# Attention with an MX-quantised gate: the quantiser, a sum fold and the relu move to other rounds

**Profiler page.** One profiled execution on the slowest core, in us unless ns is written; L12 is line 12 of the kernel. 1 busy time (PEld: TensorE's weight loads), 2 busy tenths in 40 slices (PEclk: granted clock), 3 DMA queues, 4 the chain that ended last, 5 costly groups with the idle time before them and its releaser, 6 DMA issues.

```text
span 1439.4 us, 26849 instructions
## 1 busy us (share of the span) xinstructions
PE 1324.5 (92%) x9694; PEld 742.6 (52%) x9694; DVE 1088.1 (76%) x2216; ACT 1007.3 (70%) x1319; POOL 1206.8 (84%) x567
## 2 busy tenths in 40 slices
PE   8999899988999999997999989998899999999898
PEld 5555445545554444554555544554454455555378
DVE  7778778876887878776778777887688777787624
ACT  5677777765777777775677777776676877777582
POOL 3789888986888888987898888998688899989946
PEclk9999999999999999999999999999999999999999
DMA  2111111211111211121221121121112111111474
GB/s 79 32 40 54 54 61 54 63 54 39 54 62 40 62 55 56 59 62 32 62 60 51 44 60 55 41 61 62 31 54 62 32 41 47 47 46 26 163 259 134
DMA packets 110656, 88.19 MB, mean 61 GB/s; under 512 B 70462, under 2 KB 84542, under 8 KB 110524
## 3 DMA queue, kind: packets, MB, share of 16 engines
q1 hardware_dynamic: 110524, 86.48, 19.8%
HBM read 70.19 MB, written 16.25 MB: 60 GB/s over the span
## 4 chain that ended last, share of the span: by engine, by line
POOL 29%; PE 22%; DVE 19%; issue 16%; ACT 11%; POOLq 0%; ACTq 0%; DVEq 0%
POOL prob_sum L1081 28%; DVE probs L1274 8%; DVE att L1225 7%; PE scores L615 7%; PE acc L710 4%; ACT probs L923 4%; ACT att L909 2%; PE extra L496 2%; PE peaks L598 2%; PE peaks L576 2%; ACT extra L850 2%; PE scores L790 2%; PE scores L622 1%; DVE extra L1170 1%; DVE quant_tmp L1171 1%
## 5 line engine op out<-in xcount | busy, mean ns | idle before, releaser
L1081 POOL TENSOR_TENSOR prob_sum<-prob_sum,probs 128x1024 f32<-128x1024 f32 x384 | 918.5, 2392 | 122.1 <-ACT probs L923 87.4
L1274 DVE TENSOR_TENSOR probs<-scores,max_rep 128x1024 f32<-128x1024 f32 x348 | 423.6, 1218 | 101.6 <-PE scores L615 76.1
L710 PE MATMUL acc<-probs,vals 128*64 128x512 f32 x2048 | 494.7, 604 | 0.0
L923 ACT ACTIVATE probs<-probs 128x1024 f32<-128x1024 f32 x348 | 368.6, 1061 | 143.0 <-DVE probs L1274 142.8
L1225 DVE CUSTOM_DVE_ANT_0 att<-peaks,att 128x512 f32<-128x512 f32 x492 | 318.5, 684 | 38.2 <-PE peaks L576 38.2
L909 ACT ACTIVATE att<-peaks 128x1024 f32<-128x1024 f32 x246 | 251.2, 1021 | 83.5 <-PE peaks L598 83.2
L615 PE MATMUL scores<-q_hi,k_hi 64*128 64x512 f32 x1024 | 260.1, 401 | 4.8 <-DVE probs L1274 4.8
L923 ACT ACTIVATE probs<-scores 128x1024 f32<-128x1024 f32 x164 | 168.0, 1024 | 133.0 <-PE scores L622 126.4
L615 PE MATMUL scores<-q_lo,k_hi 64*128 64x512 f32 x1024 | 253.7, 394 | 0.0
L615 PE MATMUL scores<-q_hi,k_lo 64*128 64x512 f32 x1024 | 253.7, 393 | 0.0
L710 PEld LDWEIGHTS acc<-probs,vals 128*64 128x64 f32 x2048 | 128.6, 137 | 213.9 <-issue 198.8
(11 more groups left out here) (186 smaller groups left out, 1541.0 us busy)
## 6 DMA issues: line engine op xcount, KB each, us to landing
max_rep<-max_scratch SPq DMA_DIRECT2D x63, 512.0 KB, 3.9
inv_sum<-inv_scratch SPq DMA_DIRECT2D x128, 128.0 KB, 2.9
att_scratch<-att SPq DMA_DIRECT2D x48, 256.0 KB, 2.3
probs<-att_scratch SPq DMA_DIRECT2D x8, 512.0 KB, 4.4
max_scratch<-turned SPq DMA_DIRECT2D x252, 1.0 KB
split_back<-att_scratch SPq DMA_DIRECT2D x6, 512.0 KB, 5.0
sums<-sum_scratch SPq DMA_DIRECT2D x128, 8.0 KB, 2.1
max_rows<-max_scratch SPq DMA_DIRECT2D x126, 2.0 KB
```

The source lines that it names most:

```text
L710: last = mm(acc[own[h], :], vals[(s // 2) % 2][:, j, own[h]], probs[j][:, h, :], start=(k == 0), stop=(k == KT - 1), tile_position=col[h])
L923: sa.activation(probs[j][:, :, :], src[:, :, :], ACT.Exp, scale=DH ** -0.5).then_inc(probs_ready, 1)
L1081: gp.tensor_tensor(prob_sum[s % 2][:, :, :], before[:, :, :], probs[order(s)[j]][:, :, :], ALU.add).then_inc(probs_summed, 1)
L1274: v.tensor_tensor(probs[j][:, :, :], scores[j % 2][:, :, :], max_rep[s % 2][:, :, :], ALU.subtract).then_inc(subtracted, 1)
```

**Timings so far.**

| what | value |
|---|---|
| median of three runs | 1448.2 us (1444.67 to 1448.22) |
| the profiled execution | 1441.19 us |
| its span | 1439.4 us |
| busy share PE / DVE / ACT / POOL | 92% / 76% / 70% / 84% |
| granted TensorE clock, mean | 0.991 |
| one GpSimd addition of two tiles (384 of them), mean | 2392 ns |
| one exp of a tile already subtracted, mean | 1061 ns |
| one subtraction of maxima, mean | 1218 ns |

**Reference program.**

```python
xn = layernorm(x)
Q, K, V = (xn @ W for W in (Wq, Wk, Wv))          # 1024 wide, 16 heads of 64
attn = softmax(Q K^T / 8)                         # per batch and head, 1024 x 1024
s = xn + gelu(attn V) @ Wpost
# MX quantisation: blocks of 32 along the row, scale = max|block| / 7.5,
# values rounded to the fp6 e2m3 grid, then multiplied back by the scale
g = silu(mxq(xn) @ mxq(weight).T + bias)
out = x + s * g
```

**Modification.** In odd steps of all pairs but the first and three others (`quant_first`), the quantiser runs whole in round 0, where it stood spread over rounds 1 to 3; the turned tile, its weight product and the addition of the bias move from rounds 0 and 1 to rounds 1 and 2. The fold of an odd step moves from round 0 to round 2 (round 1 in the last step). On ScalarE the copy of V in round 0 goes behind the relu, and in even steps the exp of tile 1 is deferred into round 1, behind that round's relu and the copy of the accumulator.

```diff
+    def turns_now(n):
+        return n % HP == HP - 2 and n // HP + 1 < B
+
+    def quant_first(n):
+        return n > 0 and not turns_now(n)
...
         if half == 1:
-            if r == 0 and n > 0:
+            if r == 0 and quant_first(n):
+                before.append(("quant", n))
+            if r == (1 if quant_first(n) else 0) and n > 0:
                 before.append(("turn_x", n - 1))
                 behind.append(("ffn", n - 1))
...
-            if r == 1:
+            if r == 1 and not quant_first(n):
                 behind.append(("quant", n))
...
     def deferred(s, r):
-        return s % 2 == 0 and 0 < r < 3 and by_vector(s, 2 * r) and by_vector(s, 2 * r + 1)
+        return s % 2 == 0 and r < 3 and by_vector(s, 2 * r) and by_vector(s, 2 * r + 1)
...
# ScalarE
                 for r in range(4):
-                    if r == 0 and ahead and half == 1:
-                        copy_v(("v", n + 1, 1 if n > 0 else 0))
                     if s == 0:
                         copy_peaks(r, *fills(r)[0])
                     if paired(s, r) is not None:
                         rectify(*paired(s, r))
+                    if r == 0 and ahead and half == 1:
+                        copy_v(("v", n + 1, 1 if n > 0 else 0))
+                    if r == 0 and half == 1 and quant_first(n):
+                        unscale(n)
                     if r == 1 and s > 0:
                         copy_acc(s - 1)
                     if r > 0 and deferred(s, r - 1):
...
-                    if half == 1 and r == 0 and n > 0:
+                    if half == 1 and r == (1 if quant_first(n) else 0) and n > 0:
                         copy_square(("turn_x", n - 1), quant_T)
...
-                    if half == 1 and r == 1:
+                    if half == 1 and r == 1 and not quant_first(n):
                         unscale(n)
...
# VectorE
-                    if half == 1 and r == 3:
+                    if half == 1 and r == 3 and not quant_first(n):
                         quantise_tile(n, 3)
...
                     elif at is not None:
                         reduce_pair(*at)
-                    if half == 1 and r == 1 and n > 0:
+                    if half == 1 and r == 0 and quant_first(n):
+                        for part in range(4):
+                            quantise_tile(n, part)
+                    if half == 1 and r == (2 if quant_first(n) else 1) and n > 0:
                         gate_argument(n - 1)
-                    if half == 1 and r == 2:
+                    if half == 1 and r == 2 and not quant_first(n):
                         quantise_tile(n, 1)
...
-                    if half == 1 and r in (1, 2):
+                    if half == 1 and r in (1, 2) and not quant_first(n):
                         quantise_tile(n, 2 * r - 2)
...
-                    if s > 0 and (half, r) in ((0, 3), (1, 0)):
+                    if s > 0 and r == (3 if half == 0 else 2 if s < NS - 1 else 1):
                         fold_sums(s - 1)
```

More of the change, by code:

```diff
@@ L51, in extras @@
                 behind.append(("v", 1, 1))
-            turned_now = n % HP == HP - 2 and n // HP + 1 < B
-            if r == 1 and turned_now:
+            if r == 1 and turns_now(n):
                 before.append(("x", n // HP + 1, 0))
-            if r == 3 and turned_now:
+            if r == 3 and turns_now(n):
                 behind.append(("x", n // HP + 1, 1))
-            if r == 1:
+            if r == 1 and not quant_first(n):
                 behind.append(("quant", n))
```

**After the run.** Run time went down by 3.7%.

The changed kernel takes 1392.6 us (1390.4 to 1395.7), against 1447.6 us before: a ratio of 0.9625, 95% interval 0.9599 to 0.9652, or 55 us less. The profiled execution has a span of 1388.1 us.

A forecast was written before the change was run, and what follows sets the result against it. A loop through GpSimd's additions and the fold was taken to hold each pair; 0.9 us from the odd step and the even step's gain made about 1.4 us, over 28 pairs about 38 us: 1410 us, range 1392 to 1436.

The forecast's parts named there:

- The loop through GpSimd: Steady pair: GpSimd's last even-step addition releases the fold (VectorE idles 2.0 us), leading back to GpSimd's additions; the change cuts it.
- The odd step: Rounds 1 to 3 of odd steps: less work and waiting with the quantiser early, put at 0.9 us a pair.
- The even step: ScalarE in even steps: the relu, going ahead of an exp of about 1 us, brings scores forward by perhaps 0.6 us.
- The cap of 1.9 us: Steady pair of 40.4 us: the 1.9 us that TensorE leaves idle caps the gain, forecast at about 1.4 us.
- The risks: Odd round 1: turned tile stalls TensorE, or deferred exp starts GpSimd late; 0.3 us a pair lost, 1456 us; slower 0.07.

**Why the prediction was right in direction and short in size.**

The forecast was 1410 us, 38 us faster, with a range of 1392 to 1436; measured were 1392.6 us, 55 us faster. That it lies inside the range is luck: the edge is 0.6 us away, and two of the four runs (1390.4 and 1390.6 us) lie outside.

**The main cause.** Of the measured 55 us, 34 come from the early quantiser and the late fold together, and 20 from ScalarE's order. Added one after the other the parts give: quantiser alone 1436.1 us (10 us gained), quantiser and late fold 1412.9 us (23 us more), and ScalarE's order on top 1392.6 us (20 us more). The fold's move hangs on the quantiser: beside the early quantiser it gains 23 us, beside the spread one it loses 23 us (1469.7 us). ScalarE's order does not hang on either: it brings 20 to 22 us in each of three settings (from 1412.9 to 1392.6 us; from 1436.1 to 1415.4 us with the fold in round 0; from 1469.7 to 1447.7 us with the late fold beside the spread quantiser). ScalarE's order without the other two parts was not run.

**The loop through GpSimd, cut at the fold.** The forecast said that a loop holds the pair: GpSimd's last addition of an even step releases the fold, for which VectorE waits 2.0 us, and what follows starts GpSimd's additions again. In the chain that ended last GpSimd's share fell from 29% to 9%, so the loop is cut. But with only the fold moved that share fell to 7% while the kernel became 23 us slower, so cutting the loop is worth nothing by itself. With the quantiser still spread over rounds 1 to 3 the fold stood in front of its last operation, TensorE waited 1.84 us instead of 0.70 for the PSUM bank, and its granted clock fell (0.80 and 0.63 in two stretches of 3 us, 1.00 on either side). An estimate from steady pairs of that run with the lower clock (42.0 us) and without it (40.5 us) puts 17 of the 23 us on the clock. The forecast priced the parts together and does not say that the fold's move needs the other. The early quantiser does two things: it fills the fold's waiting time, 2.0 us, and the fold's place with its own 2.9 us, so that the subtraction of round 1 starts 2.34 us after that round's first product on TensorE, as before, and it clears the way on which the fold can go late.

**The odd step: 0.9 us a pair forecast.** Mis-sized: the 0.9 us was set, not added up from the savings listed for rounds 1 to 3. In steady pairs (those without layer norm or the turn of x) the term is twice as large: from fold to fold they fell from 40.39 to 38.58 us with quantiser and fold, 1.81 us. Of this 0.67 us came with the quantiser alone, about the 0.70 us that TensorE no longer waits in round 3, and 1.14 us with the fold behind it. Over all pairs it is 8.7 us in eight, 1.1 us a pair; the two parts are worth 34 us in the kernel, where 0.9 us in 28 pairs makes 25.

**The even step: relu before exp.** The forecast had the scores come forward by perhaps 0.6 us and counted 0.5 us a pair for it, 14 us in all, and nothing for the copy of V behind the relu. The two together measured 20 us, and most of it lies outside the steady pairs that the forecast was read from. The lengths of the eight pairs of one batch, in us from the fold of one odd step to the next, as the traces have them (the late fold shifts the bounds of a pair by two rounds in the last two columns):

| pairs | before | quantiser alone | quantiser and fold | all |
|---|---|---|---|---|
| three steady ones | 121.17 | 119.16 | 115.75 | 115.40 |
| the next before layer norm | 40.94 | 41.42 | 40.34 | 39.70 |
| two with layer norm of the next batch | 86.15 | 86.45 | 85.38 | 81.75 |
| two around the turn of x | 93.01 | 91.04 | 91.08 | 88.03 |
| eight pairs | 341.27 | 338.07 | 332.55 | 324.88 |

In steady pairs the order on ScalarE brought 0.1 us each, not 0.5: TensorE's wait for this relu was only 0.33 us there. Of its 7.7 us in a batch, 6.7 lie in the four pairs with layer norm or with the turn of x. In the pairs with layer norm ScalarE has other work in its queue. With the old order TensorE waited 1.11, 1.49 and 0.93 us for relus of their even steps; with the new one the first two waits are gone and the third is 0.28 us. So the mechanism was right, and its place and size were not. In the odd step in which ScalarE makes a square root for the layer norm, the copy of V ahead of the relu cost 0.5 us of its 0.57: with the old order TensorE waited 1.79 us for that relu, with the new 1.29 us, and behind the longer wait its clock fell to 0.54 in a stretch of 3 us. What the pairs around the turn of x gained was not traced to a wait.

**The cap of 1.9 us, TensorE's idle time in a pair.** This step failed as a cap on the whole. In steady pairs the gain came out at it: the mean of three fell by 1.92 us, from 40.39 to 38.47 us. It was no floor even there, since one of them takes 38.02 us, below the 38.50 us for which TensorE had been booked as busy; the same 270 matmuls of a pair are now booked with 37.79 us. Busy time held something that went away with the waits; what it was is open. And the cap was read from a steady pair alone: the other five pairs of a batch gained 10.6 us, 2.1 us each. The Trainium skill, "Perfetto Trace Analysis", section "Identifying the Most-Contended Engine", warns that TensorE's busy share is no good measure of how close one is to the roofline. This trace agrees: 38.50 us of busy time in a pair were no floor.

**The risks.** The forecast feared that the turned tile, behind the whole quantiser, would stall TensorE, and that the deferred exp would start GpSimd late. In round 1 TensorE's weight loads do wait for the quantiser now, in 24 places for 12.9 us, but its matmuls wait only 2.0 us in all. GpSimd's first addition of a step waits as long as before (56.6 us, 56.3 before). Neither took hold.

**What to carry to other kernels.**

Where an operation waits at the head of an engine's queue, work that is already owed can be put in front of it; here that filled the wait and took the work out of the place where it hurt. Moving only the waiting operation away puts its length in front of something else. Before an operation moves, look at what stands directly behind its new place, and who waits for that: here 1.25 us in front of the last user of a PSUM bank cost more than the 2.0 us wait that it saved, and by the estimate above the larger part of the cost was not the wait but the lower clock behind it. A price read from a steady pair need not hold in the pairs that have other work: here those gave two thirds of the gain. In an engine near its limit, do not take the busy time of a trace that has waits in it for a floor.

**What the runs showed of the hardware.**

A difference of two tiles in SBUF on VectorE takes 0.65 us, as long as no GpSimd addition is running when it starts. The first 24 of the kernel before (count: min, median, max ns), and then the last seven of the old kernel with only the fold moved, into round 3:

```profile
L1218 DVE TENSOR_TENSOR early_diff<-k_hi x24: 650/652/2462, 50.9 to 1017.6; 128x512 fp32r<-128x512 f32 x24
```

```profile
L1218 DVE TENSOR_TENSOR late_diff<-k_hi x7: 2385/2831/2877, 1062.6 to 1308.3; 128x512 fp32r<-128x512 f32 x7
```

Each of these seven began behind the start of an addition and ended 0.54 to 0.56 us after its end. One of the first 24 of that run shows the same: it was issued at 720.12 us behind an addition that ran from 719.93 to 722.31 us, and ended at 722.85 us, 0.54 us after it. Where the starts lie more than 0.05 us apart, what starts first goes first: in the kernel before, most differences began 0.3 us ahead of an addition and took 0.65 us, and the addition was the longer one (2.60 us at 720.18 us, where one with no difference beside it took 2.39 us). Over the run with the fold in round 3 VectorE's busy time was 1127.1 us, against 1088.1 us before. The changed kernel pays some of it too: the median of this instruction is 1522 ns there for the first 24. The Trainium skill, "SBUF — State Buffer", section "Who interferes with whom", says that a VectorE instruction with two SBUF inputs contends with a GpSimd instruction that reads SBUF. This trace agrees, to the addition's end.

Waits of 0.7 us in round 3 left the granted clock at 1.00 in the stretches around them; waits of 1.84 us there took the run's mean from 0.991 to 0.972, though the clock fell behind 11 of 27 only. In the same way a wait of 1.79 us for a relu had the clock fall behind it in one run, and one of 1.80 us at the same place in another, with only the quantiser moved, left it at 1.00. So the length of the one wait does not decide it; what does was not found.
